# First stage of a two-layer kernel: one head group's operands staged before attention, the rest in bulk during it

### What is the reference?

```python
x = L0_attn_qkv                                   # (1, 2048, 128)
xn = layernorm(x)
# first attention: 16 heads of 8 dimensions, 4 key/value head groups
q, k, v = xn @ Wq + bq, xn @ Wk + bk, xn @ Wv + bv
scores = einsum("bhgqd,bhkd->bhgqk", q, k) / sqrt(8)
bias = slopes * (key_position - query_position)   # -inf above the diagonal
s = softmax(scores + bias) @ v @ Wo + bo
g = silu(experts_choose_tokens(xn))               # 16 experts, each takes its 128 tokens of the highest router score
x = x + s * g
# second layer: a recurrent (WKV) attention and a top-2 mixture of 8 experts
xn = layernorm(x)
x = x + wkv_attention(xn) * silu(top2_experts(xn))
```

### What does the change do?

- Before attention only head group 0's rows of `q_stack` and `k_stack` are loaded. The other groups' rows (bias, keys, queries) are loaded inside the attention loop, on the same SP queue, behind the row maxima of pairs 0, 4 and 8.
- `q_d` holds three parts rather than six products; the repetition is done on the way back in. Wk stands three times side by side, so that the key parts come out on 96 partitions.
- Parts have a buffer for each of the four chunks; ScalarE waits for VectorE's split of chunk c-2, not for its transfers.
- The products for v and the router become one matmul of 48 columns for each token tile, after the q and k products of every second chunk, ahead of all max matmuls; the softmax exponential of the router follows on ScalarE there.
- Constant rows are sent by SP rather than GpSimd, the shared expert's weights are loaded behind pair 6, and `schedule` holds back the last "pv" of a pair until `turn_out` of the pair two before is emitted.

```diff
-FIRST_COLS ... ("Wk", KVH * DH))
+FIRST_COLS ... ("Wk", 3 * KVH * DH))
...
-        if at["pv"] < len(quads):
+        if at["pv"] < len(quads) and (n_pv_end[at["pv"]] is None or at["turn_out"] >= n_pv_end[at["pv"]] - 1):
...
-        q_d = scratch("q_d", (NCH, PRODUCTS, D, QC), BF16)
+        q_d = scratch("q_d", (NCH, 3, D, QC), BF16)
...
             for c in range(NCH):
                 sp.wait_ge(parts_ready, c + 1)
+                sp.dma_start(q_d[c, :, 0:PER_GROUP].rearrange("a x t -> x a t"), q_part[0:PER_GROUP, c, :, :]
+                             ).then_inc(parts_out[c], 16)
                 first = 0
                 for n in (3, 2, 1):
-                    ps = slice(first, first + n)
-                    sp.dma_start(q_d[c, ps].rearrange("p x t -> x p t"), q_part[:, c % 2, 0:n, :]
-                                 ).then_inc(parts_out[c], 16)
-                    sp.dma_start(k_d[c, ps].rearrange("p x t -> x p t"),
-                                 k_part[:, c % 2, 3 - n, :].unsqueeze(1).broadcast_to([KD, n, QC])
+                    sp.dma_start(k_d[c, first:first + n].rearrange("p x t -> (p x) t"), k_part[0:KD * n, c, 3 - n, :]
                                  ).then_inc(parts_out[c], 16)
                     first += n
-                sp.wait_ge(parts_out[c], 96)
-                for half in range(2):
-                    rows = slice(HALF * half + BIAS_ROWS, HALF * half + KROWS)
-                    sp.dma_start(q_stack[rows, c, :, :].rearrange("r s t -> r (s t)"),
-                                 q_d[c].rearrange("p (d u s) t -> (p d) u (s t)", d=DH, u=2)[:, half, :]
-                                 ).then_inc(stack_in[c], 16)
-                    sp.dma_start(k_stack[rows, :, QC * c:QC * (c + 1)],
-                                 k_d[c].rearrange("p (d g) t -> (p d) g t", g=KVH)).then_inc(stack_in[c], 16)
+                sp.wait_ge(parts_out[c], 64)
+                load_keys(slice(0, 1), c, stack_in[c])
+                load_queries(0, c, stack_in[c])
+                sp.dma_start(q_d[c, :, PER_GROUP:D].rearrange("a x t -> x a t"), q_part[PER_GROUP:D, c, :, :]
+                             ).then_inc(parts_out[c], 16)
+            def load_queries(g, c, sem):
+                for half in range(2):
+                    at = HALF * half + BIAS_ROWS
+                    for n in (3, 2, 1):
+                        sp.dma_start(q_stack[at:at + DH * n, c, G // 2 * g:G // 2 * (g + 1), :].rearrange("r s t -> r (s t)"),
+                                     q_d[c, 0:n].rearrange("a (g u d s) t -> g u a d (s t)", g=KVH, u=2, d=DH)[g, half]
+                                     ).then_inc(sem, 16)
+                        at += DH * n
+            def load_group(g):
+                if g == 1:
+                    load_bias(slice(1, KVH), slice(G // 2, SLOTS), group_in[1])
+                    for c in range(NCH):
+                        sp.wait_ge(parts_out[c], 80)
+                        load_keys(slice(1, KVH), c, group_in[1])
+                for c in range(NCH):
+                    load_queries(g, c, group_in[g])
...
+                    if n in (0, 4, 8):
+                        load_group(n // 4 + 1)
...
             def take_qk(c):
                 if c >= 2:
-                    act.wait_ge(parts_out[c - 2], 96)
+                    act.wait_ge(parts_ready, c - 1)
...
+            parts(0)
             dve.wait_ge(weights_in, 16)
-            dve.tensor_scalar(rwT[:, :], rw_raw, nw_col[:, :], None, ALU.mult).then_inc(rwT_ready, 1)
+            dve.tensor_scalar(rwT, rwT, nw_col[:, :], None, ALU.mult).then_inc(rwT_ready, 1)
+            normalise_chunk(2)
+            parts(1)
+            values_and_logits(0)
+            normalise_chunk(3)
+            parts(2)
+            parts(3)
+            values_and_logits(1)
...
-                pe.matmul(bank[4 + c % 2][0:KD, :], Wkp[:, :], xnT[:, ts], start=True, stop=True).then_inc(k_ps, 1)
-            pe.wait_ge(weights_in, 16)
+                pe.matmul(bank[4 + c % 2][0:3 * KD, :], Wkp[:, :], xnT[:, ts], start=True, stop=True).then_inc(k_ps, 1)
+                if c % 2 == 1:
+                    pe.wait_ge(rwT_ready, 1)
+                    if c > 1:
+                        pe.wait_ge(values_logits_read, c // 2)
+                    for a in range(2 * TPC):
+                        t = TPC * (c - 1) + a
+                        mm = pe.matmul(bank[6][:, PAIR_W * a:PAIR_W * (a + 1)], xnT[:, P * t:P * (t + 1)], Wv_rwT,
+                                       start=True, stop=True)
+                    mm.then_inc(values_logits_ps, 1)
...
                     if g == 0 and (n == 0 or k != max_units[n - 1][0]):
-                        pe.wait_ge(stack_in[c], 16 * 4)
+                        pe.wait_ge(stack_in[c], STACK_LOADS)
+                    if g and chunks[k - 1][0] < g and (k != max_units[n - 1][0]):
+                        pe.wait_ge(group_in[g], GROUP_LOADS[g])
```

More of the change, by code:

```diff
@@ L66 @@
 MAX_BANKS = (0, 1, 7)
-SIDE = ("v", "route", "turn_max", "turn_out", "routeT", "token_of", "take", "hidden", "y", "attnT", "s0", "xn1")
+SIDE = ("turn_max", "turn_out", "routeT", "token_of", "take", "hidden", "y", "attnT", "s0", "xn1")
 def columns(*sizes):
@@ L210, in schedule @@
     n_chunks, n_max, n_exp = len(chunks), len(max_units), G * len(quads)
-    early = [("v", c) for c in range(NCH)] + [("route", 0), ("probs", 0), ("routeT", 0)]
+    early = [("routeT", 0), ("probs", 0)]
     topk = ([("segment", i) for i in range(3 * ROUNDS)] + [("candidates", 0)]
@@ L226, in schedule @@
     finish = [(kind, c) for c in reversed(range(1, NCH)) for kind in ("attnT", "s0", "xn1")]
+    n_pv_end = [k if kt == TPC * (chunks[k][1] + 1) - 1 else None for k, kt in quads]
     t = Engines(chunks, max_units, quads)
@@ L359, in two_layers @@
         slopes, chunk_start = (first_w[0:NCH * H, FIRST_COLS[name]] for name in ("slope", "chunk_start"))
-        bk = first_w[0:KVH * DH, FIRST_COLS["bk"]]
-        rw_raw, nw_col, hid_bias, Wv, Wo, bo_rows, nw_rows, rb_rows, gw, gb_rows, decay, first = (
-            rest_w[:, REST_COLS[name]] for name in ("rwT", "nw_col", "hid_bias", "Wv", "Wo", "bo_rows", "nw_rows",
+        bk = first_w[0:3 * KVH * DH, FIRST_COLS["bk"]]
+        rwT, nw_col, hid_bias, Wo, bo_rows, nw_rows, rb_rows, gw, gb_rows, decay, first = (
+            rest_w[:, REST_COLS[name]] for name in ("rwT", "nw_col", "hid_bias", "Wo", "bo_rows", "nw_rows",
                                                     "rb_rows", "gw", "gb_rows", "decay", "first"))
@@ L368, in two_layers @@
         bqs = sb("bqs", [D, 1])
-        rwT = sb("rwT", [D, E0])
+        Wv_rwT = rest_w[:, REST_COLS["Wv"].start:REST_COLS["rwT"].stop]
         ident = sb("ident", [P, P])
@@ L428, in two_layers @@
         q_f, q_rest = part(0, 2, QC), part(1024, 2, QC)
-        q_part = part(2048, 1536).bitcast(BF16).rearrange("p (i a t) -> p i a t", i=2, a=3)
+        q_part = lay1b[:, 1024:4096].bitcast(BF16).rearrange("p (i a t) -> p i a t", i=NCH, a=3)
         KD = KVH * DH
-        k_f, k_rest = part(3584, 2, QC)[0:KD], part(4608, 2, QC)[0:KD]
-        k_part = part(5632, 1536)[0:KD].bitcast(BF16).rearrange("p (i a t) -> p i a t", i=2, a=3)
+        k_f, k_rest = part(2048, 2, QC)[0:3 * KD], part(3072, 2, QC)[0:3 * KD]
+        k_part = lay1b[0:3 * KD, 4096:7168].bitcast(BF16).rearrange("p (i a t) -> p i a t", i=NCH, a=3)
         NB = NCH * H
-        bias_rows = part(7168, 3072)[0:NB].bitcast(BF16).rearrange("p (r t) -> p r t", r=BIAS_ROWS)
-        positions_f, pos_f, pos_rest = (part(10240 + QC * i, QC)[0:NB] for i in range(3))
+        bias_rows = part(8704, 3072)[0:NB].bitcast(BF16).rearrange("p (r t) -> p r t", r=BIAS_ROWS)
+        positions_f, pos_f, pos_rest = (part(11776 + QC * i, QC)[0:NB] for i in range(3))
         x_route = part(14336, TT, D)
@@ L526, in two_layers @@
         parts_out = [sem(f"parts_out{c}") for c in range(NCH)]
+        group_in = [sem(f"group_in{g}") for g in range(KVH)]
+        values_logits_ps = sem("values_logits_ps")
+        values_logits_read = sem("values_logits_read")
         slope_parts = sem("slope_parts")
@@ L626, in two_layers @@
         CLEAR_ROWS = NT1 * P // 3
+        PAIR_W = KD + E0
+        STACK_LOADS = 16 * 2 * 4
+        GROUP_LOADS = (0, 16 * (4 + 2 * NCH + 6 * NCH), 16 * 6 * NCH, 16 * 6 * NCH)
+        PER_GROUP = D // KVH
         HB, YB = (0, 1, 4), (2, 3, 5)
@@ L647, in _, with load_bias @@
             sp.wait_ge(bias_out, 16 * NCH)
-            for half in range(2):
-                hs = slice(SLOTS * half, SLOTS * (half + 1))
-                sp.dma_start(q_stack[HALF * half:HALF * half + BIAS_ROWS, :, :, :].rearrange("r c s t -> r c (s t)"),
-                             bias_d[:, :, hs, :].rearrange("c r s t -> r c (s t)")).then_inc(bias_in, 16)
+            def load_bias(of, slots, sem):
+                for half in range(2):
+                    hs = slice(SLOTS * half + slots.start, SLOTS * half + slots.stop)
```

(80 more changed lines are left out.)

62 lines of the change are left out of this document (20 added, 42 removed).

### What does the profiler show before the change?

How to read it: one execution, slowest core, us unless ns; L and a number is a source line. 1 busy time by engine, 2 the same in 40 slices (tenths; PEclk the granted TensorE clock), 3 DMA queues, 4 the chain that set the end, 5 groups by cost and what they waited for, 6 DMA issues and landing times.

```text
span 849.8 us, 14596 instructions
## 1 busy us (share of the span) xinstructions
PE 709.6 (83%) x5094; PEld 359.4 (42%) x5094; DVE 606.4 (71%) x1353; ACT 450.6 (53%) x922; POOL 207.0 (24%) x211
## 2 busy tenths in 40 slices
PE   4418878888989979998989989999896889799980
PEld 1117323232232325464544433333333547699870
DVE  7624899899898856577684876878742496888724
ACT  4110333552836757764535437787775265387751
POOL 7900000000000273040404002000000057366770
PEclk9555668695987979998977959899999789599995
DMA  6998320101001011132413003000001401244435
GB/s 155 152 218 161 82 45 1 45 1 44 11 1 54 1 54 29 39 71 57 89 41 74 26 16 73 2 1 2 2 2 54 145 28 50 60 58 66 66 34 153
DMA packets 58946, 48.08 MB, mean 57 GB/s; under 512 B 5753, under 2 KB 52601, under 8 KB 58393
## 3 DMA queue, kind: packets, MB, share of 16 engines
q1 hardware_dynamic: 48122, 37.41, 18.1%
q0 software_dynamic: 10752, 9.73, 7.7%
HBM read 27.92 MB, written 19.00 MB: 55 GB/s over the span
## 4 chain that ended last, share of the span: by engine, by line
PE 53%; DVE 21%; DMA 10%; issue 6%; ACT 4%; POOL 3%; SPq 2%; ACTq 0%; POOLq 0%; DVEq 0%
PE bank L1658 15%; PE bank L1643 12%; DVE part_max L1173 10%; PE bank L1624 6%; DMA acc_d<-arena,add_to 4%; DMA k_d<-arena 3%; PE bank L1585 3%; ACT arena L982 2%; PE bank L1628 2%; PE bank L1647 2%; PE bank L1575 2%; PE bank L1717 2%; PE bank L1706 1%; POOL acc_d L914 1%; PE bank L1757 1%
## 5 line engine op out<-in xcount | busy, mean ns | idle before, releaser
L1173 DVE TENSOR_REDUCE part_max<-bank 128x1 f32<-128x512 f32 (+3 forms) x640 | 352.3, 602 | 82.7 <-PE bank L1624 40.5
L982 ACT ACTIVATE arena<-bank 128x512 f32<-128x512 f32 (+3 forms) x640 | 295.7, 538 | 205.1 <-PE bank L1643 148.9
L1624 PE MATMUL bank<-k_stack,q_stack 60*128 60x512 bf16 (+3 forms) x640 | 201.6, 407 | 49.8 <-DVE part_max L1173 26.9
L1643 PE MATMUL bank<-q_stack,k_stack 60*128 60x512 bf16 (+3 forms) x640 | 174.8, 379 | 11.7 <-ACT arena L982 6.7
L1658 PE MATMUL bank<-arena,v_aug 128*32 128x512 f32 (+3 forms) x1280 | 159.2, 571 | 0.8 <-ACT arena L982 0.8
L1643 PEld LDWEIGHTS bank<-q_stack,k_stack 60*128 60x128 bf16 x640 | 46.5, 95 | 161.1 <-ACT arena L982 139.0
L1624 PEld LDWEIGHTS bank<-k_stack,q_stack 60*128 60x128 bf16 x640 | 53.4, 97 | 119.5 <-DVE part_max L1173 84.6
L1628 PE MATMUL bank<-hide_q,ident_b 64*128 64x128 bf16 x512 | 72.4, 242 | 0.0
L914 POOL DMA_INDIRECT acc_d<-arena,add_to x39 | 61.2, 1569 | 35.4 <-ACT arena L1062 27.3
L894 POOL DMA_INDIRECT sums_d<-arena,token_of x16 | 25.4, 1590 | 152.3 <-DVE arena L1305 148.7
L1628 PEld LDWEIGHTS bank<-hide_q,ident_b 64*128 64x128 bf16 x512 | 47.8, 106 | 19.5 <-issue 7.0
(11 more groups left out here) (269 smaller groups left out, 816.2 us busy)
## 6 DMA issues: line engine op xcount, KB each, us to landing
arena<-in_fc_dram SPq DMA_DIRECT2D x32, 256.0 KB, 2.9
q_stack<-q_d SPq DMA_DIRECT2D x8, 384.0 KB, 7.3
rows_d<-arena SPq DMA_DIRECT2D x3, 890.5 KB, 7.0
lay1b<-rows_d SPq DMA_DIRECT2D x13, 205.5 KB, 2.9
acc_d<-zeros SPq DMA_DIRECT2D x2, 1088.0 KB
q_stack<-in_w_dram SPq DMA_DIRECT2D x1, 2048.0 KB, 9.2
arena<-acc_d SPq DMA_DIRECT2D x8, 256.0 KB, 4.9
q_d<-arena SPq DMA_DIRECT2D x4, 384.0 KB, 7.9
```

Source lines behind the costliest of these rows:

```text
L982: act.activation(probsT[:, n % NP, lo:QC], bank[2 + n % 3][:, lo:QC], ACT.Exp).then_inc(probsT_ready, 1)
L1173: dve.reduce_max(part_max[:, k % 3, j % 2 * (G // 2) + j // 2, a, kc:kc + 1], bank[MAX_BANKS[n % 3]][:, 0:w], AX.X).then_inc(max_read, 1)
L1624: mm = pe.matmul(bank[MAX_BANKS[n % 3]][:, 0:w], q_stack[rows, c, slot, P * a:P * (a + 1)], k_stack[rows, g, QC * kc:QC * kc + w], start=T ...
L1643: mm = pe.matmul(bank[2 + n % 3][:, lo:QC], k_stack[rows, g, P * kt:P * (kt + 1)], q_stack[rows, c, slot, lo:QC], start=True, stop=True)
```

### How fast was the old version?

| what | value |
| --- | --- |
| time, median of 3 | 851.34 us (850.22 to 852.07) |
| profiled execution: its own time / its span | 851.57 us / 849.8 us |
| busy PE / DVE / ACT / POOL | 709.6 / 606.4 / 450.6 / 207.0 us |
| granted TensorE clock, mean of the span | 0.839 |
| chain that ended last, by engine | PE 53%, DVE 21%, DMA 10%, issue 6% |
| largest group | DVE row maxima (L1173), 640 of mean 602 ns, 352.3 us |

### What did the forecast say?

The prediction took the parts' round trip to bound the first 93 us, then VectorE and later TensorE to bound attention. Exponentials 26 us earlier, less 3 us of stall, gave 23 us: 828 us, range 814 to 842 us.

### What happened to the run time?

The edit saved 2.7% of the run time.

The changed kernel took 828.18 us (median of 4 runs, 825.68 to 833.82), the kernel before 851.71 us (median of 4, 850.22 to 854.97): a ratio of 0.9725 with a 95% interval of 0.969 to 0.976, or 23.5 us less. The profiled execution of the changed kernel took 826.78 us, its span was 825.0 us.

What follows compares the result with a forecast made beforehand.

Steps and rivals of the forecast that it cites:

- The change takes both transfer waits off the chain, 24.7 us.: First 93 us: ScalarE's slot waits for transfers of two chunks earlier, 10.58 and 14.16 us, leave the chain, 24.7 us.
- Merging v and router products saves TensorE about 7 us.: Before the first maxima: one merged product saves TensorE one router pass, about 7 us.
- About 10 us a chunk on SP's queue, first maxima at about 60 us, exponentials 26 us earlier.: SP queue from 19.4 us: about 13 transfers a chunk free it near 60 us; exponentials start near 67 us.
- 26 us less 3 us for the stall: Pair 1's maxima: some 36 bulk transfers of group 1 ahead, about 18 us of issue, cost 3 us, leaving 23 us.
- An earlier start should shift the end nearly one for one.: Attention, bound by VectorE then TensorE with the same work: the end moves nearly as much as the start.
- The way to the other side: Bulk loads delay maxima of pair 1 and later, stalling TensorE over 26 us; 30 us gives 855 us; slower: 0.06.

### Why was the prediction right, and where its reasons were not?

**The main cause.** The exponentials begin when the first row maxima have been sent, and that waits for the later of two things: SP must have worked off what stands ahead of them on its queue, and TensorE and VectorE must have the maxima ready. The change shortened both. SP was free at 57.55 us in place of 82.21 us, because it waited 5.7 us in place of 33.9 us for the four round trips of the chunks (write the parts, wait until they have landed, load the stacks). The maxima were ready at 53.19 us in place of 86.67 us. So they were sent at 57.60 us in place of 86.69 us. The first exponentials came 29.6 us earlier, those of the second pair of head group and chunk 26.4 us, and the program ended 24.8 us earlier by the spans, 23.5 us by the medians.

**What in the change did it.** No one part gives it by itself. The table sets the runs side by side: their ratio to the kernel before, when the first maxima were ready, when SP was free for them, and when the second pair's exponentials began. The ratios are of medians, the three times in us are of the one profiled execution. "GpSimd held" means that its clearing of `sums_d` and its work on `table_d` begin later. In every row the maxima were sent within 0.1 us of the later of the two.

| small first loads, v and router moved | buffer for each chunk | GpSimd held | ratio | maxima ready | SP free | second pair's exponentials |
| --- | --- | --- | --- | --- | --- | --- |
| no | no | no | 1 | 86.67 | 82.21 | 117.9 |
| no | yes | no | 1.0009 | 74.70 | 82.21 | 116.1 |
| no | no | yes (until the last stack load) | 0.9994 | 78.33 | 73.81 | 112.9 |
| no | yes | yes (until the second pair's maxima) | 0.9931 | 69.47 | 74.53 | 108.2 |
| yes | no | no | 0.9893 | 69.20 | 66.45 | 103.1 |
| yes | yes | no | 0.9838 | 58.96 | 66.70 | 100.6 |
| yes | no | yes | 0.9827 | 61.56 | 59.22 | 95.9 |
| yes | yes | yes | 0.9725 | 53.19 | 57.55 | 91.5 |

The parts of the first column together are the largest: 1.07%, 9.1 us of 851, by themselves, and 2.06%, 17.5 us, when they come on top of the buffers and the hold (0.9931 to 0.9725). Buffers and hold together give 0.69%, 5.9 us, by themselves, and 1.68%, 14.3 us, on top of the first column.

The first column holds several edits, and no run parts the two that matter. Loading head group 0 alone frees SP earlier. Moving the products for v and for the router ahead of the max matmuls makes the maxima ready sooner: in the kernel before they stood among these matmuls, and from the first row maximum until all were ready it took 26.6 us (60.11 to 86.67), in the changed kernel 12.4 us (40.77 to 53.19), both at a granted clock of 0.50, the level of 1.2 GHz. An estimate from these rows: with the small loads, the buffers and the hold, but the products left in their old place, the maxima would be ready at 62 to 67 us (40.77 us, or up to 5.5 us earlier without the 3.65 and 1.88 us of products ahead of it, plus 26.6 us), and not at 53.19 us. So both were needed for 57.60 us; how the gain divides between them is not shown. The threefold Wk, the constant rows sent by SP and the small edit of `schedule` are in that column too and were not undone alone.

Point by point:

- *"The change takes both transfer waits off the chain, 24.7 us."* The step that failed as a reason. The prediction read the two landings of 10.58 and 14.16 us as waits of ScalarE for a free part buffer. They were that too, and that path came last in the kernel before, but SP waited for the same landings before it could load the stacks, and SP's queue ended only 4.5 us ahead of that path. With a buffer for each chunk alone the maxima were ready 12.0 us earlier, SP was free no earlier, at 82.21 us, and the kernel took 851.97 us, no gain. With the rest of the change in place the buffers are worth about 8 us (836.17 us with ScalarE's wait for a free part buffer put back); 4.4 us of that show as a later second pair, and 2.9 us stand in a stretch where the profiled execution had a lower granted clock.
- *"Merging v and router products saves TensorE about 7 us."* Nothing of the merging shows. With v and router as two matmuls for each tile the changed kernel took 827.47 us; the first row maximum came 4.8 us later and the first exponential 0.5 us, because SP was not free before. What the step passed over is the new place of these products, as said above.
- *About 10 us a chunk on SP's queue, first maxima at about 60 us, exponentials 26 us earlier.* This carried the number and held: 57.60 us and 29.6 us. It took short landings for granted, and that the maxima would be ready by then. The landings were 1.7 to 2.5 us, and this needed GpSimd's clearing and table work out of the way, a line of the change that the prediction did not mention. With that work early again, the second chunk's landing grows from 1.77 to 7.71 us and the kernel takes 839.13 us, 11 us more.
- *"26 us less 3 us for the stall", which the bulk loads ahead of the second pair's maxima would make.* The stall that it named was of that size: the second pair's maxima were ready at 82.15 us and sent at 85.02 us, 2.9 us late, and the lead fell by 3.2 us between the first and the second pair. The later bulk loads have no term in the sum, and group 3's cost 7.3 us: with all groups loaded ahead of attention, the stretch from the ninth pair's first exponential to the tenth's is 27.6 us, and 34.9 us in the changed kernel, where TensorE waits 5.4 us for an expert's weights that stand behind these loads.
- *"An earlier start should shift the end nearly one for one."* The two ends agree, 26.4 us of lead at the second pair and 24.8 us at the end of the span, but in part by luck. From the second pair to the last the changed kernel takes 526.6 us, the kernel before 526.5 us; with all groups loaded ahead it is 519.7 us (one run, in which the first exponential came 55.6 us later and the kernel took 871.96 us). So an attention that is shorter by 6.8 us, for a reason that no run shows, paid for the 7.3 us stall that was not priced. In the runs with parts of the change undone the gain by the medians was 2.5 to 7 us less than the lead at the second pair, as 5.5 of 9.6 us and 8.9 of 14.8 us.
- *The way to the other side, that the bulk loads stall the order by more than was won.* It happened on a small scale: 3.7 us for group 1's loads, nothing for group 2's, 7.3 us for group 3's, 11 us in all against 29.6 us won at the first exponential. Group 1's loads hold SP for 22.8 us, and for 20.0 us of it the second pair's maxima were not ready.

So the sum came out at 828 us, but not by its first terms: 26 less 3 is what the earlier first maxima gave (measured, 29.6 less 3.2), the 24.7 and 7 us named ahead of it were not terms of it, and two further terms of about 7 us each, which it did not have, cancelled.

On why the old landings were long, the trace of the kernel before has the 16 DMA engines busy 0.87 of the time from 19 to 80 us, at 10.80 MB, and that of the changed kernel 0.36 from 19 to 57 us, at 3.71 MB. The Trainium skill, "DMA: Bandwidth & Descriptors", section "Anatomy of one DMA", gives a transfer that GpSimd issues a fixed cost of about 2 us; the section has no figure for SP's queue. The landings of SP's writes in the changed kernel are of that size, 1.72 to 2.52 us from the issue of the last write. Those of the kernel before, 10.58 and 14.16 us, were longer beside more traffic: with GpSimd's 2.06 MB held back alone the second of them fell to 5.68 us, while the first stayed at 10.90 us. That the rest is queueing behind the chunks' own 8 MB is likely and not shown.

### What carries over to other kernels?

When two engines wait for the same landing, the chain of waits names one of them; before the wait is priced, look for the other by the waits of the issuing queue, and note for both paths when each is done. The gain of shortening one ends where the other stands: 4.5 us away in the kernel before. On a queue that issues in order, what counts is what stands ahead of the first thing the critical path needs, and its length is issue time plus every wait for a landing in between. A later engine's bulk work that is not urgent belongs behind that point as well: here holding it back was worth 11 us with the rest of the change in place, and alone nothing that could be measured. Bulk loads that are moved behind that point do not vanish: group 3's stood ahead of an expert's weights and cost 7.3 us there.

### What did the runs show of the hardware?

VectorE's split of a chunk all but stood still beside GpSimd's elementwise products: a pair of subtractions of two operands in SBUF took 6.37 us against 1.29 us undisturbed, and a pair of casts 4.05 us against 0.76 us, and they ended when GpSimd's products of 4.20 and 3.95 us did. The Trainium skill, "SBUF — State Buffer", section "Who interferes with whom", says that a VectorE instruction with two inputs in SBUF contends with a GpSimd instruction that reads SBUF, that a cast can contend too, and that whichever issues second waits for the whole of the first. The ends agree: VectorE's first pair ends 0.56 us after GpSimd's first product, and its casts end 0.61 us after the second. The order of the starts does not show it here, since the record of that first pair's second subtraction starts at 30.05 us, ahead of GpSimd's product at 31.02 us. The kernel before does show it: two subtractions that started inside GpSimd's products of 4.18 and 3.95 us ended 0.56 and 0.54 us after them, and took 5.45 us as a pair.

An issue on SP's queue took between 0.3 and 0.8 us for most transfers. Bytes do not decide it: in the loads of group 1, 48, 32 and 16 KB took about 0.70, 0.61 and 0.43 us each, while the 384 KB loads of the last two chunks in the kernel before took 0.31 and 0.59 us. So many small loads are slow to issue: 24 of 16 to 48 KB held the queue for 17.35 us. From 19 to 57 us of the changed kernel the queue came last, by 4.4 us over the maxima, with the 16 engines 0.36 busy.
